# Attention: a third PSUM bank for scores, one for weighed values, and the split of the row maxima on GpSimd

## Chip, core and metric

One core of one Trainium2 chip. The metric is the device time of one execution in microseconds (us); it counts from the first to the last work on the core.

## What is computed

The kernel is a block of layers on 16 sequences of 512 tokens with 128 channels: a gated low-rank feed-forward layer, causal attention, the same feed-forward again, then two expert layers with gated linear attention between them. The change is in the causal attention alone:

```python
Q, K = (apply_rope(Q), apply_rope(K))                  # 16 heads of 8 channels
scores = jnp.einsum('bhqd,bhkd->bhqk', Q, K) / jnp.sqrt(jnp.float32(d_k))
scores = jnp.where(causal, scores, -jnp.inf)
attn = jax.nn.softmax(scores, axis=-1)
out = jnp.einsum('bhqk,bhkd->bhqd', attn, V)
```

## The kernel before

`attention_stage` works one sequence per step, 16 steps, two steps in the body of a hardware loop on VectorE, ScalarE, GpSimd and SyncE; TensorE's steps are written out. Each engine's order is written by hand, and semaphores tie the engines together.

The scores are computed twice. First they are needed with queries in the partitions, for the maximum of each row; then with keys in the partitions, for the exponents. The maximum goes into the second product as three extra rows of the query side: it is split into three bf16 parts, so that the product itself subtracts it. Masks are added by small products.

The work of a sequence is cut into 44 units, two halves (f = 0 and 1, eight heads each) of 22. A unit is one PSUM bank: one head's 512 or 384 columns, two heads of 256, or four of 128 (`FILLS`, line 505). In step s, unit j of TensorE does the exponent products of sequence s and the score products of sequence s + 1 side by side, on different row halves of the array (lines 947 to 954). Behind it:

- ScalarE takes the exponent of the bank into `probs` (line 766). The exponents have two banks, `ps_exp`: the products of unit j wait until the exponents of unit j - 2 are done (`exponent_free`, line 901).
- VectorE takes the row maximum of the score bank into `rowmax` (`row_max`, line 1012). The scores have two banks, `ps_score`: the products of unit j wait until the reduction of unit j - 2 is done (`score_free`, line 831). For sequence 0, whose scores are computed before the first step, the exponents' banks serve as well.

When a half is reduced, VectorE splits its maxima into parts (`split_maxima`, line 1020): copy to bf16, subtract, copy, subtract, with a drain before each, the first half after unit 22, the second after unit 43. TensorE transposes the parts (`turn_maxima`, line 851), VectorE copies them out of PSUM (`read_maxima`, line 1034) and SyncE's queue sends them into the query rows (`maxima`, line 638).

Between the units each engine has side steps, placed by the constants of lines 514 to 517: `E_...` after which unit on TensorE, `A_...` on ScalarE, `V_...` on VectorE. They finish the step before (the last heads' values, token transposes, output projection, sum into x) and prepare sequence s + 3 (moments, normalised x, its transpose, projections, rotations, values). GpSimd takes the power for the standard deviation (line 683) and splits the rotated q and k into three bf16 parts (`split`, line 685), which SyncE's queue writes out (`write`, line 617) and loads as stacked rows (`stack`, line 628).

The weighed values: after units 14, 24, 36 and 43 TensorE multiplies `probs` by the values of four heads (`weigh`, line 917) into one of two banks, `ps_o`. ScalarE copies the bank out (`read_o`, line 753, after exponents 16, 26 and 38, and `end_of`, line 739, after exponent 0 of the next step); TensorE transposes the copy (`turn_o`, `turn_last_o`) and VectorE divides by the row sums (`normalise`, line 1040).

```python
ps_exp = [m.psum[:, 0, :], m.psum[:, 1, :]]
ps_score = [m.psum[:, 2, :], m.psum[:, 3, :]]
ps_o = [m.psum[:, 4, :], m.psum[:, 5, :]]
...
ps_a, ps_b = m.psum[:, 6, :], m.psum[:, 7, :]
...
ps_mT = m.psum[:, 6, 0:N // 2].bitcast(BF16)
```

Banks 6 and 7 serve all side steps; the transposed maxima share bank 6 with the transposes of x and of the tokens.

## Time and profile before

| | us |
|---|---|
| median of 3 runs | 2660.17 |
| lowest and highest | 2658.05, 2663.05 |
| the profiled execution | 2663.31 |
| its span | 2661.5 |

| engine | busy us | share of the span |
|---|---|---|
| PE (TensorE matmul) | 2178.9 | 82% |
| PEld (weight loads) | 1604.4 | 60% |
| DVE (VectorE) | 1945.3 | 73% |
| ACT (ScalarE) | 1433.5 | 54% |
| POOL (GpSimd) | 1253.0 | 47% |

The profile is of one execution. Times in it are from the start of the span; "L1016" is line 1016 of the kernel, and a line of a helper stands for all its callers. The granted clock (PEclk) is TensorE's, as a share of 2.4 GHz. A matmul's end is modelled, so a busy PE may still be short of its peak. Attention takes the span from about 120 to 1035 us. In the text, a unit's time counts from its first product.

### The profile page before, as it was taken

The page shows a single profiled execution, that of the slowest core. Times are in us where ns is not written, and L with a number is a line of the kernel's source. Part 1 is how long each engine was busy: PE and PEld are TensorE (multiplying, and loading weights), DVE is VectorE, ACT ScalarE, POOL GpSimd, SP SyncE. Part 2 cuts the span into 40 slices and gives each one's busy share as a digit, 9 for nine tenths or more (in the row PEclk, how much of TensorE's full clock was granted, in tenths as well). Part 3 has the DMA queues.
Part 4 walks back from the last instruction along what each step waited for, and adds up shares of the span by engine and source line. Part 5 has one row for each costly group of instructions (what it writes and reads, how often), then busy time and mean ns, then how long its engine had stood idle before and what let it go on. Part 6 is the DMA issues. An engine that isn't in the chain of part 4 may idle for free. (4 is left out here: it accounts for less than half of the span.)

```text
span 2661.5 us, 50596 instructions
## 1 busy us (share of the span) xinstructions
PE 2178.9 (82%) x15620; PEld 1604.4 (60%) x15620; DVE 1945.3 (73%) x5227; ACT 1433.5 (54%) x2918; POOL 1253.0 (47%) x1074
## 2 busy tenths in 40 slices
PE   6658888888888886768997999388988789899990
PEld 5524444454444444757776888267777677678770
DVE  6677677677667766779885777378887888767775
ACT  4204555455445555757765666255553767556660
POOL 3232322231232223627874566567775287736561
PEclk8858899889789898888998999699999889999995
DMA  2021121112112113411125776200100111357656
GB/s 69 18 85 60 61 67 68 49 64 78 54 61 68 66 49 112 159 60 34 42 82 178 236 243 237 73 25 24 32 16 0 40 37 46 127 185 239 232 203 189
DMA packets 146721, 250.55 MB, mean 94 GB/s; under 512 B 20305, under 2 KB 100227, under 8 KB 136030
## 3 DMA queue, kind: packets, MB, share of 16 engines
q1 hardware_dynamic: 128350, 213.90, 24.4%
q0 software_dynamic: 18176, 34.14, 3.8%
q8 instruction: 111, 1.82, 0.3%
q14 instruction: 84, 0.69, 0.1%
HBM read 165.20 MB, written 85.63 MB: 94 GB/s over the span
## 5 line engine op out<-in xcount | busy, mean ns | idle before, releaser
L1016 DVE TENSOR_REDUCE attn_rowmax<-psum 128x1 f32<-128x512 f32 (+3 forms) x748 | 452.7, 636 | 232.2 <-PE psum L823 227.5
L766 ACT ACTIVATE attn_probs<-psum 128x512 f32<-128x512 f32 (+1 forms) x704 | 378.0, 562 | 433.3 <-PE psum L823 424.7
L814 PE MATMUL psum<-attn_qs,attn_ks 51*128 51x512 bf16 (+3 forms) x1024 | 270.5, 327 | 64.4 <-ACT attn_probs L766 59.2
L814 PE MATMUL psum<-attn_ks,attn_qs 48*128 48x512 bf16 (+3 forms) x1088 | 292.3, 335 | 20.8 <-DVE attn_rowmax L1016 15.3
L1356 POOL DMA_INDIRECT experts_answers<-ffn1a_y_rows,ffn1a_out_row x156 | 163.5, 1048 | 115.2 <-ACT ffn1a_y_rows L1426 75.3
L1356 POOL DMA_INDIRECT experts_answers<-ffn1b_y_rows,ffn1b_out_row x156 | 155.6, 998 | 121.6 <-ACT ffn1b_y_rows L1426 83.8
L683 POOL TENSOR_TENSOR attn_rstd<-attn_var_eps,minus_half 128x4 f32<-128x4 f32 x18 | 18.3, 1018 | 405.3 <-DVE attn_var_eps L993 405.3
L823 PE MATMUL psum<-attn_mask_qk 64*128 64x64 bf16 (+2 forms) x1496 | 200.7, 217 | 0.0
L823 PE MATMUL psum<-attn_mask_kq 64*128 64x64 bf16 (+2 forms) x1408 | 187.0, 215 | 0.0
L1724 DVE TENSOR_TENSOR ffn1b_hl<-ffn1b_h,ffn1b_hh 128x1024 fp32r<-128x1024 f32 x142 | 174.0, 1225 | 11.3 <-issue 0.9
L1724 DVE TENSOR_TENSOR ffn1a_hl<-ffn1a_h,ffn1a_hh 128x1024 fp32r<-128x1024 f32 x142 | 174.0, 1225 | 10.9 <-issue 0.4
L814 PEld LDWEIGHTS psum<-attn_qs,attn_ks 51*128 51x128 bf16 x1024 | 85.1, 99 | 159.0 <-ACT attn_probs L766 90.2
L1928 POOL TENSOR_TENSOR gla_state<-gla_state,gla_qT 128x512 f32<-128x512 f32 x128 | 160.8, 1277 | 36.7 <-DVE gla_state L2163 35.8
L1345 POOL DMA_INDIRECT experts_slots<-ffn1b_xs,ffn1b_rows x128 | 153.8, 1201 | 38.5 <-issue 38.2
L1345 POOL DMA_INDIRECT experts_slots<-ffn1a_xs,ffn1a_rows x128 | 153.4, 1199 | 38.5 <-issue 38.5
L823 PEld LDWEIGHTS psum<-attn_mask_qk 64*128 64x128 bf16 x1496 | 149.9, 105 | 34.2 <-issue 9.1
L930 PE MATMUL psum<-attn_probs,attn_v_aug 128*32 128x512 f32 (+3 forms) x2048 | 153.8, 442 | 13.3 <-ACT attn_probs L766 13.3
L2163 DVE TENSOR_TENSOR_SCAN gla_state<-psum,gla_pT 128x512 f32<-128x512 f32 x128 | 148.9, 1203 | 8.9 <-ACT gla_pT L1967 5.8
L692 POOL TENSOR_TENSOR attn_qparts<-attn_q_rot,attn_q_rot_sin 128x512 bf16<-128x512 f32 x18 | 22.9, 1271 | 258.4 <-DVE attn_q_rot_sin L1010 258.4
L823 PEld LDWEIGHTS psum<-attn_mask_kq 64*128 64x128 bf16 x1408 | 127.1, 102 | 27.3 <-issue 4.7
L2046 PEld LDWEIGHTS psum<-gla_w_orep,gla_state 128*128 128x128 f32 x1088 | 130.9, 194 | 13.4 <-issue 7.7
L2046 PE MATMUL psum<-gla_w_orep,gla_state 128*128 128x128 f32 x1088 | 134.1, 277 | 4.1 <-POOL gla_state L1928 4.1
(423 smaller groups left out, 6407.0 us busy)
## 6 DMA issues: line engine op xcount, KB each, us to landing
ffn1a_w_ring<-experts_packed SPq DMA_DIRECT2D x39, 1026.5 KB, 5.1
ffn1b_w_ring<-experts_packed SPq DMA_DIRECT2D x39, 1026.5 KB, 5.1
attn_qs<-attn_spread SPq DMA_DIRECT2D x72, 192.0 KB
attn_ks<-attn_spread SPq DMA_DIRECT2D x72, 192.0 KB
ffn1a_x_in<-experts_slots SPq DMA_DIRECT2D x39, 264.0 KB, 4.8
ffn1b_x_in<-experts_slots SPq DMA_DIRECT2D x39, 264.0 KB
gla_answers<-experts_answers SPq DMA_DIRECT2D x32, 256.0 KB, 3.1
ffn1b_h<-experts_answers SPq DMA_DIRECT2D x16, 512.0 KB, 5.6
```

The costliest lines, as they stand in the source:

```text
L692: pool.tensor_tensor(part[:, 0, :], r[:, :], rot_sin[side][:, :], ALU.add)
L766: act.activation(probs[:, j % RING, 0:n], ps_exp[j % 2][:, 0:n], ACT.Exp, scale=SCALE).then_inc(exp_ready, 1)
L814: last = pe.matmul(out[:, a * n:(a + 1) * n], stationary[k][r * ROWS:r * ROWS + rows, at, tile_of(w)], moving[k][r * ROWS:r * ROWS + rows, ...
L823: return pe.matmul(tile, table[rows, part, 0:P], along(table[rows, part, P:P + ROWS], 1, len(heads)), start=False, stop=(part == 1))
L930: last = pe.matmul(ps_o[g % 2][32 * hh:32 * hh + 32, kt * P:N], v_aug[k][:, kt, 4 * g + hh, :], probs[:, l, at:at + n], start=(kt == 0), s ...
L1016: dve.tensor_reduce(rowmax[:, NT - 1 - w, h:h + len(heads)], score_bank(n, j)[:, 0:len(heads) * width_of(w)].rearrange("p (a c) -> p a c", ...
L1345: pool.indirect_dma_start(out=ex.slots[:, :], out_offset=bass.IndirectOffsetOnAxis(ap=rows[:, g, k, at:at + 1], axis=0), in_=xs[:, r % XS_ ...
L1356: pool.indirect_dma_start(out=ex.answers[:, :], out_offset=bass.IndirectOffsetOnAxis(ap=out_row[:, j % OUT_RING, t:t + 1], axis=0), in_=y_ ...
L1724: dve.tensor_tensor(hl[:, u % 2, cs, :], h[:, u % 2, cs, :], hh[:, u % 2, cs, :].bitcast(F32), ALU.subtract).then_inc(split_ready, 1)
L1928: pool.tensor_tensor(state[k][:, v, :], state[k][:, v, :], qT[k][:, :], ALU.mult).then_inc(term_ready, 1)
L2046: last = pe.matmul(ps_o[:, t, :], state[1 - k][:, v, t * P:(t + 1) * P], w_orep[:, v, :] if v < DH else w_o[:, :], start=(v == 0), stop=(v ...
L2163: dve.tensor_tensor_scan(state[k][:, v, :], bank, pT[k][:, :], 0.0, ALU.add, ALU.mult).then_inc(dv_used, 1)
```

## The change

`ps_score` gets a third bank, and `ps_o` keeps one. The waits follow: unit j's scores wait for the reduction of unit j - 3, and `weigh` waits until the group before it has been copied out. `split_maxima` moves from VectorE to GpSimd, with waits of its own, and its first copy becomes the sum with a tensor of zeros. VectorE waits for the split of the last step's half before it reduces into that half again. The memsets of `mparts` move to GpSimd too. The side steps get other places, and SyncE sends the k parts before the maxima of the first half.

```diff
-    E_MAXIMA, E_LAST_O, E_TOKENS, E_OUT, E_TURN, E_Q, E_K, E_V, E_HALF = 2, 3, 5, 7, 9, 11, 15, 19, 25
-    A_TOKENS, A_TURN, A_V = 6, 10, 21
-    V_MAXIMA, V_LAST_O, V_NORM, V_OUT, V_Q, V_K, V_HALF, V_HALF_READ = 3, 4, 5, 8, 12, 16, 22, 26
+    E_MAXIMA, E_LAST_O, E_TOKENS, E_OUT, E_TURN, E_Q, E_K, E_V, E_HALF = 4, 3, 6, 8, 10, 12, 16, 20, 29
+    A_TOKENS, A_TURN, A_V = 7, 11, 22
+    V_MAXIMA, V_LAST_O, V_NORM, V_OUT, V_Q, V_K, V_HALF_READ = 5, 4, 6, 9, 13, 17, 31
...
-        ps_score = [m.psum[:, 2, :], m.psum[:, 3, :]]
-        ps_o = [m.psum[:, 4, :], m.psum[:, 5, :]]
+        ps_score = [m.psum[:, 2, :], m.psum[:, 3, :], m.psum[:, 4, :]]
+        ps_o = m.psum[:, 5, :]
...
-        score_bank = lambda n, j: (ps_score + ps_exp)[j % 4] if is_first(n) else ps_score[j % 2]
+        score_bank = lambda n, j: (ps_score + ps_exp)[j % 5] if is_first(n) else ps_score[j % 3]
...
                     write(0, k, s + 3)
+                    write(1, k, s + 3)
                     maxima(0, 1 - k, s + 1)
-                    write(1, k, s + 3)
...
+            def split_maxima(f, n):
+                pool.wait_ge(max_read, n * UNITS + (2 + (f + 1) * RING))
+                if not isinstance(n, int):
+                    pool.wait_ge(mT_psum, n * 2 + (1 if f else -1))
...
+                pool.tensor_tensor(part[0], r, zero[:, :, :].rearrange("p t (r h) -> p t r h", r=2), ALU.add)
+                pool.drain()
+                pool.tensor_tensor(r, r, part[0], ALU.subtract)
+                pool.drain()
+                pool.tensor_copy(part[1], r)
+                pool.drain()
+                pool.tensor_tensor(part[2], r, part[1], ALU.subtract).then_inc(mparts_ready, 1)
...
+            for f in range(2):
+                pool.memset(mparts[f][:, :, 3 * HALF:P], 0.0)
+            pool.memset(zero[:, :, :], 0.0)
+            pool.drain()
+            split_maxima(0, 0)
             with pool.Fori(0, BODIES) as i:
                 for k in range(2):
+                    split_maxima(1, i * 2 + k)
                     inverse_std(i * 2 + (k + 3))
                     split(i * 2 + (k + 3), i * 2 + (k + 2))
+                    split_maxima(0, i * 2 + (k + 1))
...
                 if not is_first(n):
-                    pe.wait_ge(max_read, n * UNITS + (j + 1))
-                elif j >= 4:
-                    pe.wait_ge(max_read, j - 1)
+                    pe.wait_ge(max_read, n * UNITS + max(j, min(j + 1, 2)))
+                elif j >= 5:
+                    pe.wait_ge(max_read, j - 2)
...
-                    pe.wait_ge(o_read, s * 4 + (g + 1))
+                    pe.wait_ge(o_read, s * 4 + (g + 2))
...
                 dve.wait_ge(score_psum, n * UNITS + (j + 1))
+                if j % RING == 0 and not is_first(n):
+                    dve.wait_ge(mparts_ready, n * 2 + (f - 1))
...
-            def split_maxima(f):
...
-            for f in range(2):
-                dve.memset(mparts[f][:, :, 3 * HALF:P], 0.0)
...
-                if j == UNITS // 2 - 1:
-                    split_maxima(0)
-            split_maxima(1)
             read_maxima(0, 0)
...
-                        if j == V_HALF:
-                            split_maxima(0)
...
-                    split_maxima(1)
```

The other lines of the diff replace `ps_o[...]` by `ps_o` in ScalarE's copies, the weighing and the first memset.

## Rows read from the trace of the kernel before

**Rows 1.** Windows: length, busy PE PEld DVE ACT POOL, PEclk, DMA share, GB/s.
```profile
168.30:199.10 30.80, 23.74 (x152) 13.39 (x154) 26.13 (x54) 0.00 (x0) 0.34 (x1) 0.50 0.17 54
406.40:457.60 51.20, 43.70 (x492) 25.14 (x488) 36.06 (x80) 26.74 (x52) 12.82 (x11) 0.90 0.19 63
663.10:717.40 54.30, 47.13 (x490) 26.30 (x488) 37.26 (x80) 26.66 (x52) 12.85 (x11) 0.81 0.18 60
```

**Rows 2.** Waits of the plain step: total us, times, longest.
```profile
PEld psum L814 <- DVE attn_rowmax L1016: 2.6, 8, 0.7
...
PE psum L814 <- ACT attn_probs L766: 3.8, 11, 0.5
```

**Rows 3.** Windows: slow-clock stretches of the plain step, then the long one.
```profile
411.50:418.30 6.80, 5.37 (x40) 4.01 (x40) 3.56 (x11) 2.17 (x5) 0.00 (x0) 0.50 0.03 7
...
432.00:435.40 3.40, 3.40 (x26) 2.74 (x26) 1.56 (x4) 0.97 (x3) 3.26 (x4) 0.50 0.67 226
...
667.50:677.80 10.30, 8.53 (x71) 6.02 (x68) 6.12 (x15) 4.00 (x8) 0.00 (x0) 0.50 0.01 3
...
698.20:708.50 10.30, 10.13 (x89) 5.52 (x90) 6.95 (x14) 5.94 (x12) 0.00 (x0) 0.50 0.41 132
```

**Rows 4.** Timeline (start us, us, work, [idle before]): PE, units 0 and 2.
```profile
406.38 0.39 PE L814 MATMUL psum<-attn_qs,attn_ks 51*128 51x512 bf16 x1
...
407.61 0.39 PE L814 MATMUL psum<-attn_qs,attn_ks 51*128 51x512 bf16 x1 [0.50 <-ACT attn_probs L766]
```

**Rows 5.** Timeline, DVE and PE: units 2 to 5.
```profile
409.64 1.29 DVE L1016 TENSOR_REDUCE attn_rowmax<-psum 128x1 f32<-128x512 f32 x2
...
410.38 0.33 PE L814 MATMUL psum<-attn_ks,attn_qs 48*128 48x384 bf16 x1 [0.49 <-DVE attn_rowmax L1016]
...
411.95 0.29 DVE L1045 TENSOR_TENSOR attn_o_tok<-psum,attn_inv 128x128 f32<-128x128 f32 x1
...
412.30 1.12 PE L869 MATMUL psum<-ident,attn_o_tok 128*128 128x128 f32 x4 [0.92 <-DVE attn_o_tok L1045]
```

**Rows 6.** Timeline, DVE: before the steps.
```profile
120.67 0.46 DVE L1061 MEMSET attn_mparts<- 128x208 uint32 x2
...
180.65 0.18 DVE L1026 CAST attn_mparts<-attn_rowmax 128x32 bf16<-128x32 f32 x1
...
181.54 12.17 DVE L1016 TENSOR_REDUCE attn_rowmax<-psum 128x1 f32<-128x512 f32 x22
...
194.69 0.40 DVE L1037 COPY attn_mT<-psum 24x512 bf16<-24x512 bf16 x1
```

**Rows 7.** Timeline, PE: landmarks of the rest of the step.
```profile
420.89 1.13 PE L798 MATMUL psum<-attn_xT,attn_w_proj 128*128 128x512 f32 x2 [0.41 <-ACT attn_xT L716]
...
423.94 0.39 PE L814 MATMUL psum<-attn_qs,attn_ks 51*128 51x512 bf16 x1 [0.41 <-ACT attn_probs L766]
...
424.45 2.36 PE L930 MATMUL psum<-attn_probs,attn_v_aug 128*32 128x512 f32 x32
...
431.77 1.90 PE L804 MATMUL psum<-attn_w_v,attn_xT 128*128 128x128 f32 x8 [0.20 <-DVE attn_k_rot_sin L1010]
...
444.09 0.28 PE L814 MATMUL psum<-attn_qs,attn_ks 51*128 51x256 bf16 x1
...
448.12 2.36 PE L930 MATMUL psum<-attn_probs,attn_v_aug 128*32 128x512 f32 x32
```

**Rows 8.** Timeline, POOL and DVE; last, line 277 (ns min/median/max).
```profile
425.98 1.27 POOL L692 TENSOR_TENSOR attn_qparts<-attn_q_rot,attn_q_rot_sin 128x512 bf16<-128x512 f32 x1 [15.22 <-DVE attn_q_rot_sin L1010]
...
435.90 1.15 POOL L696 TENSOR_TENSOR attn_k_rot<-attn_k_rot,attn_kparts 128x512 f32<-128x512 f32 x1
...
437.19 1.16 POOL L698 TENSOR_TENSOR attn_kparts<-attn_k_rot,attn_kparts 128x512 bf16<-128x512 f32 x1
...
437.32 1.08 DVE L1028 TENSOR_TENSOR attn_rowmax<-attn_rowmax,attn_mparts 128x32 f32<-128x32 f32 x1
...
L277 POOL TENSOR_TENSOR ffn0a_shift<-ffn0a_minus_mean,ffn0a_rstd x8: 201/202/204, 9.7 to 90.3; 128x8 f32<-128x8 f32 x8
```

More of the change, by code:

```diff
@@ L558, in attention_stage @@
         o_tokT = sb("o_tokT", [P, N])
+        zero = sb("zero", [P, NT, HALF])
         junk = sb("junk", [P, 4])
@@ L698, in split @@
                     pool.tensor_tensor(part[:, 2, :], r[:, :], part[:, 1, :], ALU.subtract).then_inc(rot_used, 1)
+            def split_maxima(f, n):
+                pool.wait_ge(max_read, n * UNITS + (2 + (f + 1) * RING))
+                if not isinstance(n, int):
+                    pool.wait_ge(mT_psum, n * 2 + (1 if f else -1))
+                r = rowmax[:, :, f * HALF:(f + 1) * HALF].rearrange("p t (r h) -> p t r h", r=2)
+                part = [mparts[f][:, :, 0:3 * HALF].rearrange("p t (r a h) -> p t r a h", r=2, a=3)[:, :, :, a, :]
+                        for a in range(3)]
+                pool.tensor_tensor(part[0], r, zero[:, :, :].rearrange("p t (r h) -> p t r h", r=2), ALU.add)
[5 more added lines that the diff above has]
+                pool.tensor_tensor(part[2], r, part[1], ALU.subtract).then_inc(mparts_ready, 1)
             inverse_std(1)
@@ L742, in end_of @@
                 act.wait_ge(oT_psum, s * 4 + 1)
-                act.activation(oT[:, :], ps_o[1], ACT.Copy).then_inc(o_read, 1)
+                act.activation(oT[:, :], ps_o, ACT.Copy).then_inc(o_read, 1)
             def tokens_of(s):
@@ L755, in read_o @@
                         act.wait_ge(oT_psum, s * 4 + (g + 2))
-                        act.activation(oT[:, :], ps_o[g % 2], ACT.Copy).then_inc(o_read, 1)
+                        act.activation(oT[:, :], ps_o, ACT.Copy).then_inc(o_read, 1)
                     for j in range(UNITS):
@@ L929, in weigh @@
                             l, at = fills[4 * of + hh]
-                            last = pe.matmul(ps_o[g % 2][32 * hh:32 * hh + 32, kt * P:N], v_aug[k][:, kt, 4 * g + hh, :],
+                            last = pe.matmul(ps_o[32 * hh:32 * hh + 32, kt * P:N], v_aug[k][:, kt, 4 * g + hh, :],
                                              probs[:, l, at:at + n], start=(kt == 0),
@@ L1018, in row_max @@
                                   AX.X, ALU.max).then_inc(max_read, 1)
-            def split_maxima(f):
-                r = rowmax[:, :, f * HALF:(f + 1) * HALF].rearrange("p t (r h) -> p t r h", r=2)
-                part = [mparts[f][:, :, 0:3 * HALF].rearrange("p t (r a h) -> p t r a h", r=2, a=3)[:, :, :, a, :]
-                        for a in range(3)]
-                dve.drain()
-                dve.tensor_copy(part[0], r)
-                dve.drain()
-                dve.tensor_tensor(r, r, part[0], ALU.subtract)
-                dve.drain()
-                dve.tensor_copy(part[1], r)
-                dve.drain()
-                dve.tensor_tensor(part[2], r, part[1], ALU.subtract).then_inc(mparts_ready, 1)
             def read_maxima(f, n):
@@ L1059, in _ @@
             dve.memset(rowmax[:, 0, 3:4], 0.0).then_inc(x_done, 1)
-            for f in range(2):
-                dve.memset(mparts[f][:, :, 3 * HALF:P], 0.0)
-            dve.memset(ps_o[1], 1.0).then_inc(pv_done, 1)
+            dve.memset(ps_o, 1.0).then_inc(pv_done, 1)
             dve.memset(oT[:, 0:1], 0.0).then_inc(pv_done, 1)
```

## The prediction

> **What bounds the kernel now.** The change touches only the attention stage, so I took windows of single steps first: the scores of sequence 0 take 30.8 us and an ordinary step 51.20 us; one step of the sixteen takes 54.3 [rows 1]. In the ordinary step PE is busy 43.7 of 51.2 us, VectorE (DVE) 36.1, ScalarE (ACT) 26.7, GpSimd 12.8 [rows 1]. PE is therefore the engine to follow, and the other three matter where PE waits for them. The list of waits of that step says how often: PE's weight loads wait 2.6 us in 8 places for `rowmax`, that is, for a score bank that VectorE has not yet emptied; its matmuls wait 3.8 us in 11 places for `probs`, the exponents' banks [rows 2]. The clock is the third limit: in two stretches of the step, 6.8 and 3.4 us long, PE is granted 0.50 (1.2 GHz), elsewhere 1.00 [rows 3].
>
> Times below are from the first products of an ordinary step, at 406.38 us [rows 4]. The step of 51.20 us ends at the next step's first products.
>
> **Three score banks.** Before, unit j's scores wait for the reduction of unit j-2, after for that of j-3. At unit 4 this is seen best: the exponent products are out, the score products come only at 410.38, after a 0.49 us wait, because VectorE had the moments to compute and began the reductions of units 2 and 3 at 409.64 [rows 5]. With a third bank that wait falls on unit 1, long reduced. All 8 such waits could go: 2.6 us a step at most. But a unit also needs the exponents of j-2, and that loop stays two banks deep: units 0 and 2 start at 406.38 and 407.61, 1.23 us for two units, with ACT as the releaser of the second [rows 4]. VectorE's own pace is 12.17 us for 22 reductions, 0.55 us a unit [rows 6]. So in a run of units the third bank buys almost nothing: 0.61 us a unit by ACT's loop; it buys something where VectorE is late from other work.
>
> **One bank for the weighed values.** `weigh(g)` now waits for the copy of the group before. The copies follow exponents 0, 16, 26 and 38; the products that overwrite the bank follow units 14, 24, 36 and 43. Each copy is at least five units earlier, so I cost this at nothing; its cover is those units, and without it the copy's ACT time would stand before each of the four products.
>
> **Side steps moved.** The chain of tokens, output projection, turn of x, projections and rotations moves one unit later on PE, ACT and VectorE; `turn_maxima(1)` moves from unit 2 to 4, `turn_maxima(0)` from 25 to 29, its copy from 26 to 31. I follow one step, before and after.
>
> (a) Up to the tokens. VectorE starts the reduction of unit 2 at +3.3 [rows 5] both ways. After it come three units (1.66), the normalisation (0.6, my estimate from its last instruction of 0.29 [rows 5] and a reciprocal before it), unit 5 (0.55) and the copy of the maxima (0.40 [rows 6]), which the token transposes must await as they share its bank: +6.45, against +5.9 [rows 5]. PE has by then done unit 6 as well, but sits idle some 1.4 us instead of 0.92 [rows 5]. No gain, no loss.
>
> (b) Up to the first projection: the same pattern one unit later. The tokens come 0.55 us later; unit 6 no longer follows them (384 columns at 1.2 GHz, 0.32). Each later wait for a copy by ACT has one unit inside it, as before, only another one. So the projection starts at about +14.7 instead of +14.5 [rows 7], with units 0 to 12 done instead of 0 to 11.
>
> (c) From there to the first weighing: before, units 12, 13 and 14, of which 14 waits 0.41 us for ACT; weighing at +18.1, 3.56 us after the projection's start [rows 7]. After, only 13 and 14 are left, whose banks are free: less one unit (512 columns and masks, 0.3) and less the wait with the part that its pipeline hides (0.6): 2.65 us, +17.35. Gain 0.7.
>
> (d) To the values: one more unit (16) comes before the second projection, 0.25 of the gain back; the chain projection, reduction, rotation, reduction, rotation keeps its length. Values at +24.95 against +25.4 [rows 7]; but unit 20 has run inside that chain and no longer follows, another 0.45. Gain 0.9 in all.
>
> (e) Units 25 to 30: the transposes of maxima (four of 128 columns, 0.3 with their fill) move into a wait for ACT; unit 31 at +36.5 against +37.7 [rows 7]. Gain 1.2.
>
> (f) Units 31 to 36 lose their waits for `rowmax` but keep ACT's loop: 0.35 for the first and five times 0.6 make 3.35 us to the third weighing, against 4.0 before, so +39.9 against +41.7 [rows 7]. Gain 1.75. The rest of the step is ACT's pace and stays.
>
> Sum: 51.20 - 1.75 = 49.45 us a step, 28 us over sixteen.
>
> **GpSimd splits the maxima.** VectorE loses eight instructions a step: 0.89 us for an undisturbed split (180.65 to 181.54 [rows 6]), and in the half-step one 0.89 more, because its subtraction took 1.08 us [rows 8]. That one ends at 438.40, GpSimd's last instruction of the rope at 438.35 [rows 8]. By the Trainium skill ("SBUF — State Buffer", "Who interferes with whom") a VectorE instruction with two SBUF inputs and a GpSimd one that reads SBUF exclude each other for the whole instruction; this row agrees, and by the rule no split on VectorE would meet this lock any more. I give the 2.7 us no term of its own: they are off PE's path in this step except through the waits counted above.
>
> GpSimd gains four dependent operations of 128x32 per split. The trace has none of that size: 128x8 takes 0.202 us, 128x512 takes 1.16 [rows 8]. 128x32 is nearest the small one: on the line between them 0.25 us, with 0.14 us for each of three drains (435.90 + 1.15 to 437.19 [rows 8]), 1.4 us a split. Its place: the rope takes GpSimd 12.4 us (425.98 to 438.35 [rows 8]), and starts at +19.7 after, so the split of half 0 runs from +32.1 to +33.5; PE asks for it after unit 29, at +35.15. Margin 1.6 us. The split of half 1 starts when unit 43 is reduced, some 2 us before the step's end, and PE asks at +3.5. Behind the wait stand all of PE's later units, so a late split costs one for one. The ends: 0.20 us an operation gives nothing; 1.16 gives 5.1 us for the split and a stall of 2.0 us in each step.
>
> The new waits of VectorE (before units 0 and 22, for the split a step older) and of GpSimd (for transposes a step older) are met long before. On SP the k parts go out before the half-0 maxima instead of after them; three issues no longer wait for VectorE's copy, and the maxima are needed only at the next step. Nothing.
>
> **Once.** Before the steps, VectorE reduces sequence 0 back to back with two splits between (0.89 each), and the first step waits for it: 1.8 us. The memset of `mparts`, 0.46 us, leaves VectorE's start [rows 6]. Together 2.2.
>
> **Sum.** 28 + 2.2 = 30.2 us. The profiled execution took 2663.3 us (span 2661.5), 3.1 above the median of 2660.2; that is the excess of its one long step, which I can't expect again or exclude. From the median: **2630 us**. A measurement of this kernel can tell 0.2%, 5.3 us, from no change.
>
> **Rivals.**
> A, the clock takes the gain: the steps return to 51.2 us, PE arriving earlier and finding more of its work at 1.2 GHz. For it: the long step has the same work on VectorE and ACT within 1.2 us, and mostly more of PE's time at the low clock [rows 1, 3], so a step's length hangs on where the clock falls. Against: nothing in the rows ties it to 51.2. Time 2660.2 - 2.2 = 2658. Chance 0.12.
> B, ACT's two banks take the gain of (d) to (f), leaving 0.7 us a step: 2660.2 - 11 - 2.2 = 2647. Chance 0.12.
> C, the clock stays up: PE is busy 5.37 + 3.40 us in the slow stretches [rows 3]; at 2.4 GHz that is at most 4.4 us less. With half of it, 3.95 us a step: 2595. The wait in (a) speaks against it. Chance 0.10. Beside it: by the Trainium skill ("TensorE: Matmul & The Clock Gate", "A second HAM failure mode: psum-queue depth-cycling") short idle times between groups of matmuls that cycle through PSUM banks make the clock fall again and again; fewer of them would give this time.
> D, slower: one idle piece of 1.4 us before the tokens keeps the clock down for longer. Place: from (a) to the projection. Price: the long step had 10.3 + 10.3 us at 0.50 instead of 6.8 + 3.4 [rows 3] and took 3.1 us more [rows 1]. It decides from 1.75 / 3.1 x 10.4 = 5.9 us more at 1.2 GHz in each step; with 10.4 more, 51.2 - 1.75 + 3.1 = 52.55 a step, 2660.2 + 21.6 - 2.2 = 2680. Chance 0.11.
> E, GpSimd is late at unit 29: it begins to cost at (35.15 - 32.1 - 0.42) / 4 = 0.66 us an operation; at 1.16 the stall of 2.0 us eats the 1.75 and 4 us more: 2660.2 + 4 - 2.2 = 2662. Chance 0.07.
> That leaves 0.48 for the forecast (2614 to 2645).
>
> **Numbers.** The range reaches from most of C, 2598, to E, 2663 at its upper edge: left out are D (0.11) and the far end of C. Faster: forecast, B, C, 0.70. Within 0.2%: A and about half of E, 0.15. Slower: D and the rest, 0.15.
>
> **What would show it.** Right: steps of 49 to 50 us, no wait of PE for `rowmax` over 0.2 us, units 13 and 14 without a wait after the projection, GpSimd's new operations at about 0.25 us and no PE wait for `mparts`, 1.8 us less for sequence 0. Wrong: a PE wait for `mparts` (E), more than 10.2 us a step at 0.50 (A, D), or waits for `probs` grown by what those for `rowmax` lost (B).

## The result and the profile after

The changed kernel takes 2620.83 us (median of 4 runs, 2616.45 to 2624.00) against 2659.63 us: ratio 0.9844, 95% interval 0.983 to 0.9859, 38.8 us less. Forecast were 2630 and a range of 2598 to 2663.

The profiled execution of the changed kernel took 2616.45 us (span 2614.7), 46.9 us less than that of before. First look, where: the group of the exponents, its duration in ns and the start of its first and its last member, before and after.

```profile
L766 ACT ACTIVATE attn_probs<-psum x704: 485/597/632, 199.2 to 1021.5; 128x512 f32<-128x512 f32 x112, 128x384 f32<-128x384 f32 x64
```

```profile
L791 ACT ACTIVATE attn_probs<-psum x704: 485/597/622, 198.7 to 975.0; 128x512 f32<-128x512 f32 x112, 128x384 f32<-128x384 f32 x64
```

From the first exponent to the last, the sixteen steps take 776.3 us instead of 822.3: 46.0 of the 46.9 us, some 2.9 a step. Second, windows of the kernel after, columns as in [rows 1]: the scores of sequence 0, then three ordinary steps (so the second to the fifteenth are called, but for the long one of before): seven are like the first of these, six like the second, one like the third.

```profile
170.00:198.70 28.70, 23.21 (x149) 12.83 (x151) 24.61 (x46) 0.00 (x0) 3.06 (x12) 0.50 0.18 58
...
442.10:490.20 48.10, 38.92 (x492) 21.84 (x488) 33.47 (x72) 26.48 (x52) 14.71 (x19) 0.96 0.20 68
...
345.40:394.50 49.10, 40.21 (x494) 22.45 (x490) 33.65 (x72) 26.48 (x52) 14.72 (x19) 0.93 0.20 66
...
490.80:541.50 50.70, 41.76 (x494) 23.38 (x490) 33.55 (x72) 26.47 (x52) 14.71 (x19) 0.90 0.19 64
```

Two things differ from [rows 1]: VectorE is busy 2.6 us less and GpSimd 1.9 more, as the moved split wants; and the granted clock is 0.96, 0.93 or 0.90 where every ordinary step of before had 0.90. "Slow time" below is the time of a step at 0.50: 10.2 us in each ordinary step of before [rows 3], after it 3.4, 6.8 and once 10.2, always in one piece. The steps follow it: 48.1, 49.1, 50.7. Where the piece lies in the 48.1 us step, and where it doesn't (windows):

```profile
442.10:450.70 8.60, 5.32 (x73) 3.07 (x69) 7.77 (x25) 5.55 (x12) 1.02 (x1) 1.00 0.21 78
450.70:454.10 3.40, 3.40 (x28) 2.83 (x28) 0.91 (x2) 0.99 (x2) 0.00 (x0) 0.51 0.04 8
454.10:490.20 36.10, 30.20 (x396) 15.94 (x392) 24.80 (x47) 19.94 (x40) 13.70 (x18) 1.00 0.21 71
```

The second stretch of before, 432.0 to 435.4 around the values, is gone in every step. Third, waits of the 48.1 us step (as [rows 2]):

```profile
PEld psum L839 <- ACT attn_probs L791: 6.2, 13, 0.6
PE psum L839 <- ACT attn_probs L791: 4.3, 10, 0.5
...
PE psum L894 <- DVE attn_mT L1050: 1.5, 1, 1.5
...
PEld psum L839 <- DVE attn_rowmax L1043: 0.8, 3, 0.3
```

PE's weight loads waited 2.6 us in 8 places for `rowmax` [rows 2], now 0.8 in 3. The waits for `probs` grew, those of the products from 3.8 to 4.3, those of the weight loads to 6.2 from 5.6, in the kernel before:

```profile
PEld psum L814 <- ACT attn_probs L766: 5.6, 13, 0.6
```

Fourth, the timeline of PE in that step (first products at 442.07), then in a 49.1 us step (first products at 344.83), then GpSimd's split of half 0 in the first of them.

```profile
448.66 0.63 PE L894 MATMUL psum<-ident,attn_o_tok 128*128 128x128 f32 x4 [1.47 <-DVE attn_mT L1050]
...
456.62 1.12 PE L823 MATMUL psum<-attn_xT,attn_w_proj 128*128 128x512 f32 x2 [0.88 <-ACT attn_xT L741]
...
459.20 2.36 PE L955 MATMUL psum<-attn_probs,attn_v_aug 128*32 128x512 f32 x32
...
466.75 1.16 PE L829 MATMUL psum<-attn_w_v,attn_xT 128*128 128x128 f32 x8 [0.87 <-DVE attn_k_rot_sin L1035]
...
475.58 0.38 PE L879 MATMUL psum<-attn_ident_b,attn_mparts 128*128 128x128 bf16 x4
```

```profile
344.83 0.39 PE L839 MATMUL psum<-attn_qs,attn_ks 51*128 51x512 bf16 x1
...
360.30 1.13 PE L823 MATMUL psum<-attn_xT,attn_w_proj 128*128 128x512 f32 x2 [0.89 <-ACT attn_xT L741]
...
362.87 2.36 PE L955 MATMUL psum<-attn_probs,attn_v_aug 128*32 128x512 f32 x32
...
370.43 1.16 PE L829 MATMUL psum<-attn_w_v,attn_xT 128*128 128x128 f32 x8 [0.87 <-DVE attn_k_rot_sin L1035]
...
384.36 2.36 PE L955 MATMUL psum<-attn_probs,attn_v_aug 128*32 128x512 f32 x32
```

```profile
474.06 0.25 POOL L710 TENSOR_TENSOR attn_mparts<-attn_rowmax,attn_zero 128x32 bf16<-128x32 f32 x1
...
475.19 0.25 POOL L716 TENSOR_TENSOR attn_mparts<-attn_rowmax,attn_mparts 128x32 bf16<-128x32 f32 x1
```

PE reaches the values 24.68 us into the 48.1 us step and 25.60 us into the 49.1 us step; before it was 25.4 [rows 7]. GpSimd's operations take the 0.25 us that were forecast (the cast 0.21). They end at 475.44, and PE's transposes start 0.14 us later, at 475.58. That is no margin: in all fourteen ordinary steps the distance is 0.14 to 0.15 us, and it is the same 0.15 where GpSimd is made late (below) and PE waits for it. GpSimd is just in time, not early by 1.6 us.

So two theories stood for the 2.9 us a step. **Schedule**: PE meets fewer waits, as the forecast summed it at the clock of before. **Clock**: PE's idle pieces lie otherwise, the clock stays up for longer, and that pays. And a third question: does one part of the change bring it all?

### The profile page after: what moved, and what is told of

The parts are those of the page before. It is cut to its first block and busy times, and to the rows that moved or that the text cites. A ratio compares the mean times of both kernels' runs of the same rounds, so it can differ in the third digit from the quotient of the medians.

```text
span 2614.7 us, 50653 instructions
## 1 busy us (share of the span) xinstructions
PE 2112.2 (81%) x15620; PEld 1559.3 (60%) x15620; DVE 1906.7 (73%) x5089; ACT 1430.8 (55%) x2918; POOL 1284.8 (49%) x1209
## 5 line engine op out<-in xcount | busy, mean ns | idle before, releaser
L839 PE MATMUL psum<-attn_qs,attn_ks 51*128 51x512 bf16 (+3 forms) x1024 | 256.1, 316 | 73.4 <-ACT attn_probs L791 68.1
L839 PE MATMUL psum<-attn_ks,attn_qs 48*128 48x512 bf16 (+3 forms) x1088 | 276.1, 324 | 7.5 <-DVE attn_rowmax L1043 5.6
L848 PE MATMUL psum<-attn_mask_qk 64*128 64x64 bf16 (+2 forms) x1496 | 195.4, 213 | 0.0
L848 PE MATMUL psum<-attn_mask_kq 64*128 64x64 bf16 (+2 forms) x1408 | 181.2, 209 | 0.0
L848 PEld LDWEIGHTS psum<-attn_mask_qk 64*128 64x128 bf16 x1496 | 143.4, 101 | 25.2 <-issue 7.7
L1727 DVE CAST ffn1b_hh<-ffn1b_h 128x1024 fp32r<-128x1024 f32 x142 | 100.3, 706 | 48.4 <-ACT ffn1b_h L1405 48.2
```

The source lines that it names most:

```text
L839: last = pe.matmul(out[:, a * n:(a + 1) * n], stationary[k][r * ROWS:r * ROWS + rows, at, tile_of(w)], moving[k][r * ROWS:r * ROWS + rows, ...
L848: return pe.matmul(tile, table[rows, part, 0:P], along(table[rows, part, P:P + ROWS], 1, len(heads)), start=False, stop=(part == 1))
L1727: dve.tensor_copy(hh[:, u % 2, cs, :], h[:, u % 2, cs, :])
```

## The experiments

Each ratio is to runs of the kernel before beside it (medians 2660 to 2664 us). Attention is from the first to the last exponent's start in the profiled execution, clock its mean granted clock by the view of windows.

| kernel | median us | ratio (95%) | attention us | clock |
|---|---|---|---|---|
| before | 2659.63 | | 822.3 | 0.89 |
| after | 2620.83 | 0.9844 (0.983 to 0.9859) | 776.3 | 0.94 |
| banks alone | 2645.02 | 0.9934 (0.9911 to 0.9957) | 799.7 | 0.91 |
| places alone | 2670.42 | 1.0031 (1.0012 to 1.0049) | 828.2 | 0.89 |
| GpSimd's split alone | 2657.23 | 0.9973 (0.9957 to 0.999) | 817.1 | 0.90 |
| before, three products more | 2654.93 | 0.9968 (0.9944 to 0.9991) | 811.2 | 0.91 |
| after, split on VectorE | 2657.82 | 0.998 (0.9959 to 1.0001) | 816.6 | 0.89 |
| after, banks of before | 2656.99 | 0.9974 (0.9956 to 0.9993) | 815.4 | 0.90 |
| after, places of before | 2646.42 | 0.9938 (0.992 to 0.9955) | 807.9 | 0.91 |
| after, eight products more | 2587.38 | 0.9719 (0.9702 to 0.9737) | 747.2 | 0.99 |
| after, chain one unit later | 2640.08 | 0.9918 (0.9897 to 0.9939) | 798.0 | 0.93 |
| eight products, third bank to exponents | 2610.58 | 0.9813 (0.9792 to 0.9834) | 767.7 | 0.98 |
| eight products, GpSimd late | 2640.85 | 0.9909 (0.9873 to 0.9945) | 800.5 | 0.92 |
| eight products, split on VectorE | 2630.94 | 0.9882 (0.9855 to 0.991) | 786.8 | 0.95 |

### One part alone

**The banks alone**, on the kernel before:

```diff
-        ps_score = [m.psum[:, 2, :], m.psum[:, 3, :]]
-        ps_o = [m.psum[:, 4, :], m.psum[:, 5, :]]
+        ps_score = [m.psum[:, 2, :], m.psum[:, 3, :], m.psum[:, 4, :]]
+        ps_o = m.psum[:, 5, :]
...
```

> The kernel before with the banks alone changed: three for scores, one for weighed values; split on VectorE and all places as before. Schedule theory (what the change saves is PE's waits, counted at the clock of before): the eight waits for rowmax go, those from unit 31 to the third weighing are worth some 0.85 us a step and the rest hardly more, so about 14 us less, 2645, at an unchanged 10.2 us of slow clock a step. Clock theory (what pays is that the clock falls for a shorter time): it depends on whether the second slow stretch, near +25, stays; if it does, steps of 51 and 2655; if it goes, under 50 and 2635 or less. Rival, the single bank costs: PE's weighing waits for ScalarE's copies, over 2665.

Measured 2645.02 us. Two of its ordinary steps have the slow time of before at the places of before (+5.0 and +25.5); one of them, and one with less slow time, as windows:

```profile
699.80:749.90 50.10, 41.29 (x494) 23.84 (x489) 35.70 (x81) 26.57 (x52) 12.82 (x11) 0.90 0.19 65
249.50:298.90 49.40, 40.20 (x494) 22.81 (x490) 35.63 (x81) 26.63 (x52) 12.84 (x11) 0.93 0.20 67
```

Its waits in the first of these:

```profile
PE psum L814 <- ACT attn_probs L766: 4.3, 11, 0.5
PEld psum L814 <- DVE attn_rowmax L1016: 0.2, 1, 0.2
```

At one and the same clock the third bank takes 2.4 us of waits for `rowmax` out of a step and shortens it by 1.1 us. This is the schedule theory. Five other steps have as much slow time elsewhere and take 50.3 to 51.0 us; seven have 6.8 us of it and take 49.4 to 50.0. So the 17.9 us measured are schedule in part and clock in part, and the 14 us of the schedule theory were met only by both. No wait of the weighing for ScalarE's copy is in the list: one bank for the weighed values costs nothing that shows.

**The places alone**, on the kernel before:

```diff
-    E_MAXIMA, E_LAST_O, E_TOKENS, E_OUT, E_TURN, E_Q, E_K, E_V, E_HALF = 2, 3, 5, 7, 9, 11, 15, 19, 25
+    E_MAXIMA, E_LAST_O, E_TOKENS, E_OUT, E_TURN, E_Q, E_K, E_V, E_HALF = 4, 3, 6, 8, 10, 12, 16, 20, 29
...
```

> The kernel before with the new places of the side steps alone; two banks each and the split on VectorE as before. Schedule theory: units 13 and 14 after the first projection without a wait and unit 20 inside the rotation chain, 0.9 us a step, 14 us in all, 2645, while the waits for rowmax (2.6 us a step) stay. Clock theory: the first slow stretch starts later (+6 to +8) and the second is not there, so slow time falls from 10.2 to 3.4 to 6.8 us a step and the steps to 49.5: 2632. Rival, one part alone is the whole gain: 2621.

Measured 2670.42 us, slower; none of the three had that. SyncE's order is that of before here, k parts behind the maxima. Steps differ widely; two windows:

```profile
253.10:306.90 53.80, 45.71 (x490) 25.71 (x489) 37.23 (x81) 26.70 (x52) 12.84 (x11) 0.84 0.18 60
361.20:411.10 49.90, 41.03 (x494) 23.07 (x490) 36.82 (x81) 26.62 (x52) 12.85 (x11) 0.97 0.19 65
```

The same work takes 53.8 us with 17 us of slow time and 49.9 with 3.4. With two score banks the places gain nothing at equal slow time either: its steps with 10.2 us of it took 50.8 to 52.4 (before: 51.2).

**GpSimd's split alone**, at the places of before:

```diff
                 for k in range(2):
+                    split_maxima(1, i * 2 + k)
                     inverse_std(i * 2 + (k + 3))
                     split(i * 2 + (k + 3), i * 2 + (k + 2))
+                    split_maxima(0, i * 2 + (k + 1))
...
-                        if j == V_HALF:
-                            split_maxima(0)
...
```

> The kernel before with the split of the maxima on GpSimd alone (and the k parts sent ahead of the maxima); banks and places as before. Schedule theory: 1.8 us before the steps and 0.46 of memset, and of the 1.78 us of VectorE a step only what stood in the waits for rowmax behind the split, some 0.5 us a step: 2650. Rival, VectorE's split stands on the path: 1.8 us a step and the 2.2, 2629. Rival, GpSimd late: its split of half 0 ends at about +33.4 and PE asks after unit 25 at +33.7, so a wait of PE for mparts appears as soon as PE comes earlier by more than 0.3 us. Clock theory: no change of the slow time, so not under 2650.

Measured 2657.23 us. Windows of the scores of sequence 0 and of a step:

```profile
169.20:197.90 28.70, 23.68 (x152) 13.37 (x154) 24.58 (x46) 0.00 (x0) 3.03 (x12) 0.50 0.18 59
...
404.00:455.20 51.20, 43.68 (x491) 25.28 (x489) 33.87 (x72) 26.75 (x52) 14.71 (x19) 0.90 0.19 64
```

Ahead of the steps 2.1 us are gained [rows 1]. A step has 2.2 us less of VectorE and is as long as before. Before, the step that starts at 406.38 [rows 4] ends here, after 51.31 us and not 51.20:

```profile
457.69 0.39 PE L814 MATMUL psum<-attn_qs,attn_ks 51*128 51x512 bf16 x1
```

From first products to first products the ordinary steps of before come down from 51.6 to 51.2 us, those of this kernel from 51.3 to 51.2. Of the 5.2 us that its attention is shorter by, 3.1 are the long step of before, which this profile lacks.

### All but one part

From the changed kernel, one part is undone in each: the split of the maxima is VectorE's again, or the banks are two and two, or the places are those of before. With the split, SyncE's order of before comes back too.

```diff
-                    split_maxima(0, i * 2 + (k + 1))
...
+                        if j == V_HALF:
+                            split_maxima(0)
```

> The changed kernel with the split of the maxima back on VectorE (after its unit 22 and 43); the three banks and the new places stay. Earlier runs: banks alone 17.6 us faster than before, places alone 8 slower, the split alone 7 faster. Theory that the parts add: 17.6 less 8, 2650. Theory that the places pay only when the third bank takes PE's waits for rowmax out of them: near the changed kernel, steps of 48 to 49.5 with 3.4 to 6.8 us of slow clock, and only the 2.2 us ahead of the steps given back plus what VectorE's split holds up, 2623 to 2632. Theory that GpSimd's split is what lets the two others pay: steps of 50 or more, over 2640.

```diff
-        ps_score = [m.psum[:, 2, :], m.psum[:, 3, :], m.psum[:, 4, :]]
-        ps_o = m.psum[:, 5, :]
+        ps_score = [m.psum[:, 2, :], m.psum[:, 3, :]]
+        ps_o = [m.psum[:, 4, :], m.psum[:, 5, :]]
```

> The changed kernel with two banks for scores and two for weighed values, as before; new places and GpSimd's split stay. Theory that the third bank carries the others: like the places alone, PE waits for rowmax after the first units, slow time over 6.8 us in many steps, 2655 to 2670. Theory that the parts add (8 slower, 7 faster): 2661. Theory that GpSimd's split frees enough of VectorE for two banks to do: under 2640.

```diff
-    V_MAXIMA, V_LAST_O, V_NORM, V_OUT, V_Q, V_K, V_HALF_READ = 5, 4, 6, 9, 13, 17, 31
+    V_MAXIMA, V_LAST_O, V_NORM, V_OUT, V_Q, V_K, V_HALF_READ = 3, 4, 5, 8, 12, 16, 26
...
```

> The changed kernel with the side steps at the places of before (turn of half 0 after unit 25, not 29); banks and GpSimd's split stay. Theory that the parts add: 17.6 and 7, so 2636, with the clock of the banks alone (6.8 to 10.2 us slow). PE asks for the split of half 0 some 4 units earlier than in the changed kernel, at about +32.5 where GpSimd ends at +33.2: a wait for mparts of 0.5 to 1 us a step, 8 to 16 us, would bring it back to 2645 to 2652 (GpSimd late). Theory that the new places give the last gain: at least 10 us slower than the changed kernel, 2631 or more; else under 2626.

Measured 2657.82, 2656.99 and 2646.42 us. Against the changed kernel's 2620.83, each part taken away costs 26 to 37 us of the 39; alone the three made -17.9, +7.5 and -5.7 us. Nothing adds up, and no part is the whole. Without GpSimd's split (windows of two steps of one profile):

```profile
408.20:459.60 51.40, 42.82 (x491) 23.95 (x489) 36.51 (x81) 26.86 (x52) 12.86 (x11) 0.90 0.18 63
...
919.20:968.30 49.10, 40.02 (x491) 22.43 (x489) 36.42 (x81) 26.80 (x53) 12.86 (x11) 0.97 0.19 67
```

Once it has the clock of the changed kernel it is 1.0 us a step behind it; but in most steps it has not. Not all of that is the split's. PE waits for the k rows at the start of eleven of the fourteen ordinary steps, 0.2 to 1.9 us, as here:

```profile
612.88 0.37 PE L814 MATMUL psum<-attn_ks,attn_qs 48*128 48x512 bf16 x1 [1.44 <-DMA attn_ks<-attn_spread]
```

SyncE sends the k parts out some 41 us into a step here, 32 us in the changed kernel, which has this wait in no step. The wait is there in the three kernels that join the new places to SyncE's order of before, and of the others only in two ordinary steps of the one with the chain a unit later. No run undoes the order alone, so the 37 us are those of split and order together. Without the third bank, every step from the third to the fifteenth (one of them):

```profile
454.30:505.50 51.20, 43.23 (x492) 24.10 (x490) 33.86 (x72) 26.52 (x52) 14.74 (x19) 0.90 0.19 64
```

51.20 us again, with 10.2 us of slow time, though 3.4 of it lies at +40.0 and not at +25.6. With the places of before, PE asks for the maxima four units earlier, and GpSimd is late in nine of the fourteen ordinary steps, by 1.3 to 1.5 us, as one theory had it:

```profile
588.20 0.38 PE L879 MATMUL psum<-attn_ident_b,attn_mparts 128*128 128x128 bf16 x4 [1.34 <-POOL attn_mparts L716]
```

In this step and three of the other eight the clock does not fall behind that idle piece before the next step. Its window, from the idle piece on:

```profile
586.80:612.60 25.80, 18.30 (x270) 10.27 (x264) 19.18 (x47) 15.38 (x31) 2.83 (x9) 1.00 0.28 95
```

### Products that nobody needs

If the clock theory is right, work added in an idle piece of PE should make the kernel faster. The products write into the bank of the weighed values, which the next weighing overwrites. Before (three of them, into `ps_o[1]`) and after (eight):

```diff
                     if j == E_TOKENS:
+                        for _ in range(8):
+                            pe.matmul(ps_o[:, 0:2 * (P + ROWS)], ident_b[:, :], mask_kq[:, :, :].rearrange("p a c -> p (a c)"),
+                                      start=True, stop=True)
                         turn_tokens(s)
```

> The kernel before with three products of 384 columns, whose result nobody reads, in PE's idle piece of 0.92 us ahead of the token transposes, in each step. It adds work and takes none away. Clock theory: with that idle piece filled the clock falls later or for a shorter time, slow time under 10.2 us a step, and steps up to 2 us shorter: 2630 to 2655. Schedule theory: the idle piece is not what makes the clock fall; the slow time stays at 10.2 and the products cost nothing or up to 0.1 us a step: 2660 to 2663.

> The changed kernel with eight products of 384 columns, whose result nobody reads, in PE's idle piece of 1.47 us ahead of the token transposes. Adds work, takes none away. Clock theory, the idle piece brings the first slow stretch: the stretch of 3.4 to 6.8 us near +8 goes, and with it 1 us a step or more, 2600 to 2612. Rival from the same fill in the kernel before (the slow time moved to +32 and was 10.2 us again in most steps): the slow time only changes its place, 2615 to 2630. Schedule theory: no change, 2617 to 2625.

**Before**, 2654.93 us, just inside the clock theory's range, but not by its reason. Windows: a step, its two parts, and another step.

```profile
454.00:505.20 51.20, 44.38 (x497) 24.25 (x493) 37.05 (x81) 26.55 (x52) 12.85 (x11) 0.90 0.19 63
454.00:485.90 31.90, 26.83 (x297) 14.71 (x293) 24.79 (x54) 16.75 (x34) 12.85 (x11) 1.00 0.13 44
485.90:496.20 10.30, 10.12 (x90) 5.54 (x91) 7.00 (x14) 6.00 (x12) 0.00 (x0) 0.50 0.38 127
606.70:656.40 49.70, 42.40 (x497) 23.52 (x493) 36.97 (x81) 26.52 (x53) 12.85 (x11) 0.97 0.19 66
```

The clock stays up at the filled place and at +25, and falls at +32.5 instead, for 10.2 us: the slow time moved, and the step is 51.2 us as ever. Three of its steps escaped, at 49.7 to 50.2 us. So at 3.4 us of slow time (two of the three) the order of before takes 49.7 to 50.2 us, that of after 48.1.

**After**, 2587.38 us, 33 us faster than the change, with more to do, and further down than the clock theory had it. A step, its added products, and its waits:

```profile
435.00:481.60 46.60, 38.80 (x500) 21.36 (x498) 33.39 (x72) 26.44 (x52) 14.74 (x19) 1.00 0.21 70
```

```profile
439.51 1.47 PE L988 MATMUL psum<-attn_mask_kq,attn_ident_b 128*128 128x384 bf16 x8
441.05 0.63 PE L894 MATMUL psum<-ident,attn_o_tok 128*128 128x128 f32 x4
```

```profile
PE psum L839 <- ACT attn_probs L791: 4.3, 10, 0.5
PEld psum L839 <- DVE attn_rowmax L1046: 0.8, 3, 0.3
```

Twelve of the ordinary steps have no slow time at all and take 46.6 us. The waits shown are those of the changed kernel, to the digit, and the filled 1.47 us is gone; the tokens' transposes start 6.59 us into the step, as they did. What changed is the clock: it costs 1.5 us for the first 3.4 us of slow time (48.1 against 46.6), 1.0 for the next, 1.6 for the third (one step). The price hangs on the place: the other two ordinary steps of this kernel have 3.4 us at +33, and are 0.8 and 1.0 us longer.

**Work of its own in that place.** The chain from the tokens on one unit later:

```diff
-    E_MAXIMA, E_LAST_O, E_TOKENS, E_OUT, E_TURN, E_Q, E_K, E_V, E_HALF = 4, 3, 6, 8, 10, 12, 16, 20, 29
+    E_MAXIMA, E_LAST_O, E_TOKENS, E_OUT, E_TURN, E_Q, E_K, E_V, E_HALF = 4, 3, 7, 9, 11, 13, 17, 21, 30
...
```

> The changed kernel with the whole chain from the token transposes on one unit later (tokens after unit 7, values after 21, turn of half 0 after 30), nothing added. PE's idle piece of 1.47 us ahead of the tokens then has unit 7 inside it, some 0.6 us of work of its own. Clock theory: with the idle piece under 1 us the first slow stretch shrinks or goes, steps of 46.6 to 48.1, 2585 to 2612. Rival, what counts is that products run in the whole piece (as the eight added ones did): slow time stays at 3.4 to 6.8 us, 2615 to 2630. Schedule theory (a unit sooner or later changes nothing): 2617 to 2625.

Measured 2640.08 us, outside all three. Timeline and window of one step:

```profile
604.82 0.63 PE L894 MATMUL psum<-ident,attn_o_tok 128*128 128x128 f32 x4 [1.01 <-DVE attn_mT L1050]
```

```profile
599.00:648.10 49.10, 38.91 (x488) 22.04 (x488) 33.28 (x73) 26.20 (x53) 14.74 (x19) 0.97 0.19 66
```

1.01 us of the idle piece stay, the slow time too (3.4 to 10.2 us a step), and at 3.4 us a step is 1.0 us or more longer than before the shift: GpSimd starts later and PE now waits for `mparts` in each step (0.64 us in this one). A shorter idle piece alone did not keep the clock up here.

### With the clock up: what the rest is worth

Added to the kernel with eight products, whose steps of 46.6 us are the measure.

```diff
-        ps_exp = [m.psum[:, 0, :], m.psum[:, 1, :]]
-        ps_score = [m.psum[:, 2, :], m.psum[:, 3, :], m.psum[:, 4, :]]
+        ps_exp = [m.psum[:, 0, :], m.psum[:, 1, :], m.psum[:, 4, :]]
+        ps_score = [m.psum[:, 2, :], m.psum[:, 3, :]]
...
```

> The changed kernel with the eight added products (2587 us, no slow clock), and the third bank given to the exponents: three for exponents, two for scores. At an unchanged clock it tells which loop holds PE. Forecast's claim, that the loop by ScalarE's two banks sets the pace of a run of units: of 4.3 us a step of waits for probs two to three go, 2540 to 2555. Rival, VectorE's pace of 0.55 us a unit is as tight: the waits for probs become waits for rowmax, 2580 to 2595. Rival, slower: with two score banks VectorE's side work stops PE again, idle pieces appear and the slow clock with them, over 2600.

Measured 2610.58 us: slower. Window and waits of a step without slow time:

```profile
438.90:486.20 47.30, 41.08 (x503) 22.07 (x496) 33.64 (x72) 26.43 (x53) 14.70 (x19) 1.00 0.20 69
```

```profile
PE psum L839 <- DVE attn_rowmax L1046: 4.0, 9, 0.8
```

The waits for `probs` went (0.2 us are left), and as many for `rowmax` came: VectorE's loop is as tight as ScalarE's, and the bank is better with the scores by 0.7 us a step. That is 11 of the 23 us; slow time in five of the ordinary steps goes with the rest, as the second rival had it.

```diff
                     split(i * 2 + (k + 3), i * 2 + (k + 2))
+                    pool.tensor_tensor(late[:, :], late[:, :], late[:, :], ALU.add)
+                    pool.drain()
                     split_maxima(0, i * 2 + (k + 1))
```

> The changed kernel with the eight added products, and on GpSimd one more sum of 128x512 (1.16 us and a drain, result unused) ahead of the split of half 0 in each step. It measures the margin with which GpSimd's split is in time. By the forecast, margin 1.6 us: nothing, 2585 to 2590. By the trace of the changed kernel, margin 0.1 to 0.2 us: PE waits 1.1 to 1.2 us for mparts in each step, 18 us, 2605; if that idle piece brings one slow stretch of 3.4 us a step with it, 16 more, 2621.

Measured 2640.85 us: 53 us for an operation of a little over 1 us on an engine busy 15 us of 47. Timeline of GpSimd and of PE, and windows of one step:

```profile
882.02 0.25 POOL L717 TENSOR_TENSOR attn_mparts<-attn_rowmax,attn_mparts 128x32 bf16<-128x32 f32 x1
...
882.42 0.58 PE L883 MATMUL psum<-attn_ident_b,attn_mparts 128*128 128x128 bf16 x4 [1.50 <-POOL attn_mparts L717]
```

```profile
881.90:892.20 10.30, 9.73 (x82) 4.81 (x86) 5.15 (x10) 4.18 (x7) 0.25 (x1) 0.50 0.16 53
848.50:899.80 51.30, 42.55 (x504) 22.92 (x500) 33.39 (x72) 26.59 (x52) 15.77 (x20) 0.90 0.18 63
```

GpSimd had no margin: in twelve of the fourteen ordinary steps PE waits 1.4 to 1.7 us, what the added sum (1.04 us here) and the start of the split behind it take. In those twelve the clock falls within that idle piece or up to 2 us behind it, and stays low for 3.4 to 10.2 us in all. In the other two it was low at +23 already, for 3.4 us; PE came that much later, and did not wait. The wait itself would be 16 x 1.5 = 24 us at most; the rest goes with the clock. Seven of its steps, this one among them, have 10.2 us of slow time and take 51.2 to 51.5 us.

**The split back on VectorE**, with the eight products (the same edit as in the first kernel without one part, so SyncE's order of before is back as well):

> The changed kernel with the eight added products and the split back on VectorE. Without the products the split on VectorE took 2658 us against 2621 and had 6.8 to 13.7 us of slow clock in a step. Theory that GpSimd's split saves only VectorE's time: 2.2 us ahead of the steps and up to 0.9 us a step for the half in the middle, 2589 to 2603, with the clock up. Theory that the split on VectorE makes idle pieces of its own that bring the slow clock, wherever they are filled: slow time of over 5 us a step again, 2620 or more.

Measured 2630.94 us. Windows of its best and its worst step:

```profile
551.90:599.30 47.40, 39.93 (x499) 21.89 (x497) 36.33 (x81) 26.76 (x53) 12.86 (x11) 1.00 0.19 69
...
251.50:304.90 53.40, 45.63 (x499) 25.28 (x497) 36.82 (x81) 26.81 (x53) 12.86 (x11) 0.84 0.18 62
```

With the clock up this costs 0.8 us a step, the wait for the k rows included (0.2 to 0.6 us in the steps without slow time), and the 2.1 ahead of the steps: 15 us. The other 29 of the 43.6 us come with the slow time. Four of the five steps that open with a wait of over 0.6 us for the k rows have slow time, 6.8 to 17 us; what the split alone would have brought, this run does not tell.

## Why the prediction was right, and where not

The time came 9 us under the forecast, inside the likeliest case's own range, and the sign was right. The way to it was only half so. Of its signs, GpSimd's 0.25 us, units 13 and 14 without a wait and the gain for sequence 0 came; the steps were 48.1 to 50.7 us long instead of 49 to 50, and waits for `rowmax` reached 0.3 us instead of 0.2.

**Ahead of the steps**: 2.1 us by the windows, where 1.8 were forecast for the split, and GpSimd's split alone shows the same. The memset's 0.46 us does not show: the reductions began between 167.6 and 170.1 us in the runs, with no rule. In the changed kernel they began 1.7 us later than before, so that the first exponent comes only 0.5 us earlier.

**Third bank, (e) and (f)**: right in mechanism; at the clock of before the bank alone gave 1.1 us a step at best. The third weighing comes at +39.53 in the 49.1 us step, forecast +39.9, and from there to the end both kernels take 9.6 us, as forecast. By its own figures (f) gives 1.8 us, not 1.75; and the step followed is 51.31 us long, not 51.20.

**One bank of values**: no cost shows, as said.

**Places, (a) to (d)**: (a) stands, tokens at +6.59 and 1.47 us of idle time (+6.45 and 1.4). (c) stands: 2.57 us from the first projection to the weighing in the 49.1 us step, 2.65 forecast. The gain of 0.9 us at the values does not, and (b) lost it. With the 6.8 us of slow time ahead of them that the sum assumed, the projection starts at +15.47 instead of +14.7, and the values at +25.60, no sooner than before; +14.55 and +24.68 came only where that stretch was 3.4 us. All of that step's gain lies behind the values, where the second slow stretch was. The idle time that moved was costed, what the clock makes of it was not.

**The sum of 1.75 us a step**, with the slow time of before, is the step that failed. The one step of the changed kernel with 10.2 us of slow time took 50.7 us, 0.5 less than before, not 1.75. (It has it in one piece, which before had not.) The others took 48.1 and 49.1 because their slow time was 3.4 and 6.8. By the price in the windows (1.0 us from 3.4 to 6.8, 1.6 from there to 10.2) the clock brought 2.6 and 1.6 us of their 3.1 and 2.1. Read the other way, at 3.4 us of slow time, the new order is 1.6 to 2.1 us ahead of the old one with products added: waits that went away pay most where PE is fast, and 1.0 to 1.5 of the 3.1 us are left for the clock. The split between schedule and clock thus depends on the clock at which it is taken, and no run gives one share. That the gain needs the clock, the three kernels without one part (clock 0.89 to 0.91) and the eight products bear out; why the change halved the slow time stays open: with any one part out it was back at its old length or near it. That the time came within 9 us is luck in this: at the clock of before the schedule gave less than summed, and the clock gave what was not summed at all.

**Rival C** was the nearest to what happened, and its chance of 0.10 too small: the clock stayed up for about half the slow time. "The wait in (a) speaks against it" was right in kind, for that wait holds the last slow stretch; with it filled the steps take 46.6 us. By the Trainium skill ("TensorE: Matmul & The Clock Gate", "A second HAM failure mode: psum-queue depth-cycling") a kernel whose PE cycled through PSUM banks and idled briefly and often between groups of matmuls had its clock go down and up again and again. The changed kernel agrees: one slow stretch in each ordinary step, behind the idle piece of 1.47 us. But not every idle piece of that size does it: with the places of before, four of nine pieces of 1.3 to 1.5 us had no slow time behind them. What else it takes, no run shows.

**Rival A**: "nothing in the rows ties it to 51.2" held for the rows, not for the runs. The kernel before, GpSimd's split alone, the changed kernel without the third bank, the one with three products and many steps of the one with GpSimd late all settle at 51.2 us with 10.2 us of slow time, which lies at +5 and +25.5, at +5.9 and +40.0, or at +32.5 to +33. A kernel there can lose work and waits, and its step is no shorter. Why 51.20 stays open; so does why the three products moved the slow time to +32.5, where PE's last idle pieces were of 0.29 and 0.51 us.

**Rivals B and D**: some of B is there, for PE's waits for `probs` grew by 0.5 and 0.6 us where those for `rowmax` lost 1.8. D named the right idle piece, but the slow time of a step fell with it instead of growing.

**GpSimd late, rival E**: the operation was right (0.25 us), the margin not: 1.6 us became nothing, as PE came 1.6 us earlier than forecast (unit 31 at +34.9 for +36.5), while GpSimd hung on the rotation, which came little earlier. Faster PE eats margins that other engines gave it.

**VectorE's freed 2.7 us** (2.6 measured) got no term. At the clock of before that holds (51.2 for 51.2 to 51.3), with the clock up split and order together are worth 0.8 us a step.

**SyncE's order** was put at nothing. With the new places and the order of before PE waits up to 1.9 us for the k rows, so there it is not nothing; how much it is worth, no run shows.

**"The rest of the step is ACT's pace"** was half the truth: third bank to the exponents, and VectorE holds PE as much.

## What to carry to other kernels

Cost a change to PE's waits twice: at the clock of before, and with the slow stretches moved or gone, since one idle piece of 1.5 us on PE here cost more by the clock that followed than by itself. If a part of a change, tried alone, gives nothing or harms, it may still carry the others: here none could be taken out without losing 26 us or more, and alone the best gave 17.9. Undo one thing at a time: here SyncE's order went back with the split, and the two can't be told apart. A short distance between one engine's end and another's start is a margin only if it differs from that of a step that waits. Where PE idles for a known wait, products that nobody reads are a cheap trial: eight in the changed kernel gave 2587.38 us, 1.3% under it and the best version found, while three in the kernel before mostly moved the slow time.

## What the runs showed of the hardware beside that

I had not expected that eight products more in each step could take 33 us off the changed kernel, or that an operation of 1.04 us on GpSimd could add 53 us, the first by the clock, the second by it in good part. Nor that orders with different waits settle at one length, 51.2 us a step.
